# The attention output's normalization on GpSimd, a row copy in quad 15, and K's projection in two halves

### What does this kernel compute?

```python
h = _layernorm(x, axis=-1) * (1 + ca) + sa
x = x + ga * _L0_attn_ref(h, Wq, Wk, Wv)     # y = out + h; (y - mean) / sqrt(var + EPS) over (tokens, channels)
h = _layernorm(x, axis=-1) * (1 + cb) + sb
x = x + gb * _L0_ffn_ref(h, w1, b1, w2, b2, w3, b3, gate_w)   # top 2 of 8 experts
```

### What does the change do?

z, (y - mean) x scale, is computed by GpSimd for batches 0 to 13 instead of by ScalarE; the mean that is stored for them is already negated, therefore `add`. The second copy of a batch's rows is made by ScalarE in quad 15 instead of 12, and GpSimd waits for it ahead of the second group of scatters, not the first. K's projection, one product in quad 4, becomes two half products in quads 4 and 5, and h_turn, the transpose of x2's normalized rows, goes from quad 5 to quad 6.

```diff
--- before.py
+++ after.py
@@ -75,14 +75,14 @@
 def misc_uses(b):
 
     uses = [
-        (1, "max_rows", b - 1, 1), (5, "h_turn", b - 3, 0), (7, "logits", b - 3, 0), (13, "pos", b - 3, 0), (8, "mean", b - 2, 0),
+        (1, "max_rows", b - 1, 1), (6, "h_turn", b - 3, 0), (7, "logits", b - 3, 0), (13, "pos", b - 3, 0), (8, "mean", b - 2, 0),
         (9, "max_rows", b, 0), (11, "var", b - 2, 0), (15, "z_turn", b - 2, 0),
     ]
-    uses += [(q, what, b + 2, 0) for q, what in ((2, "x_turn"), (3, "q"), (4, "k"))]
+    uses += [(q, what, b + 2, 0) for q, what in ((2, "x_turn"), (3, "q"), (5, "k"))]
     uses += [(0, "v", b + 1, 0)]
     if b == 0:
         uses = [u for u in uses if u[2] == 0]
-        uses += [(q, what, 2, 0) for q, what in zip((1, 2, 4), FRONT)]
+        uses += [(q, what, 2, 0) for q, what in zip((1, 2, 5), FRONT)]
     if b == NB:
         uses = [u for u in uses if u[1] not in ("z_turn", "max_rows") or u[2] == b - 1]
         uses += [(2, "count", 0, 0), (3, "count", 1, 0)]
@@ -910,14 +910,16 @@
                 pool.wait_ge(s_f_mv, TT * (f + 1))
                 pool.tensor_scalar(f_ve[:], f_mv[:, :, 1], EPS, None, ALU.add).then_inc(s_f_ve, 1)
 
-            def y_move(b):
+            def y_center(b):
 
                 pool.wait_ge(s_y_rstd, b + 1)
                 if b:
                     pool.wait_ge(s_z, b)
                 pool.tensor_tensor(y_scale[:], mod[:, 2, b:b + 1], y_rstd[:], ALU.mult).then_inc(s_y_scale, 1)
                 pool.wait_ge(s_y_scale, b + 1)
-                pool.tensor_tensor(y_shift[:], y_mean[:], y_scale[:], ALU.mult).then_inc(s_y_shift, 1)
+                if b:
+                    pool.wait_ge(s_misc_full, misc_index("z_turn", b - 1) + 1)
+                pool.tensor_scalar(z[:], y[:], y_mean[:], y_scale[:], ALU.add, ALU.mult).then_inc(s_z, 1)
 
             def gap(f):
 
@@ -1090,11 +1092,13 @@
                 pool.tensor_copy(rows[:, par, :, :, AT_W], score[:]).then_inc(s_w_col, 1)
                 pool.wait_ge(s_slot, f + 1)
                 pool.wait_ge(s_w_col, f + 1)
-                pool.wait_ge(s_h_row, 2 * (f + 1))
+                pool.wait_ge(s_h_row, 2 * f + 1)
                 pool.wait_ge(s_token, 2 * (f + 1))
 
             def scatter(f, k):
 
+                if k == 1:
+                    pool.wait_ge(s_h_row, 2 * (f + 1))
                 for t in range(TT):
                     pool.indirect_dma_start(rows_dram, bass.IndirectOffsetOnAxis(ap=slot[:, k, t:t + 1], axis=0),
                                             rows[:, f % 2, k, t], None).then_inc(s_scattered[f % 2], DMA)
@@ -1147,7 +1151,7 @@
                 if has(b, 2, NB + 1):
                     y_power(b - 2)
                 if has(b, 2, NB - 1):
-                    y_move(b - 2)
+                    y_center(b - 2)
                 if has(b, 1, NB - 4):
                     x_rows(b + 3)
                 if b == NB:
@@ -1816,9 +1820,8 @@
 
             def end_z(b):
 
-                act.wait_ge(s_y_shift, b + 1 if b < NB - 1 else NB - 1)
-                if later(b):
-                    act.wait_ge(s_misc_full, misc_index("z_turn", b - 1) + 1)
+                act.wait_ge(s_y_shift, 1)
+                act.wait_ge(s_misc_full, misc_index("z_turn", b - 1) + 1)
                 act.activation(z[:], y[:], ACT.Identity, bias=y_shift[:], scale=y_scale[:]).then_inc(s_z, 1)
 
             def y_sum_all(b):
@@ -1887,8 +1890,6 @@
                 def before(r):
                     if r == 13 and has(b, 1, WCOPY):
                         expert_first(b - 1)
-                    if r == 14 and has(b, 2, NB - 1):
-                        end_z(b - 2)
                     if r == 10 and has(b, 3, NB):
                         front_gap(b - 3)
 
@@ -1900,7 +1901,7 @@
                         y_sum_all(b - 2)
                     if r == 10 and has(b, 2, NB - 1):
                         y_squares(b - 2)
-                    if r == 12 and has(b, 3, NB):
+                    if r == 15 and has(b, 3, NB):
                         row_copy(b - 3)
                     done = r - 1 + QUADS - LAG
                     if 1 <= r <= LAG + 1 and done % 4 == 0 and has(b, 1, NB):
@@ -2010,6 +2011,15 @@
             for j in range(6):
                 ins = pe.matmul(bank[0][:, j * NB:(j + 1) * NB], wmod_sb[:, j], c_silu[:], start=True, stop=True)
             ins.then_inc(s_mod_mm, 1)
+            def first_keys(b):
+
+                pe.wait_ge(s_misc_read, misc_index("k", b))
+                pe.matmul(misc[:, 0:S // 2], wk_sb[:], hT[:, 0:S // 2], start=True, stop=True)
+
+            def last_keys(b):
+
+                pe.matmul(misc[:, S // 2:S], wk_sb[:], hT[:, S // 2:S], start=True, stop=True).then_inc(s_misc_full, 1)
+
             def fill(what, b, g=0):
 
                 n = misc_index(what, b, g)
@@ -2132,7 +2142,12 @@
                             pass_b(b, r - LAG, h)
                         if h == 1:
                             for q, what, ub, g in misc_uses(b):
-                                if q == r:
+                                if what == "k":
+                                    if q == r + 1:
+                                        first_keys(ub)
+                                    if q == r:
+                                        last_keys(ub)
+                                elif q == r:
                                     fill(what, ub, g)
                     if b == NB and r == LAG - 2:
                         pe.wait_ge(s_max, NB * STEPS)
```

### What does the profiler show before the change?

The page is one execution under the profiler, slowest core; times in us unless marked ns, Lnnn a source line. Parts: engine busy times, 40 slices in busy tenths (PEclk is TensorE's granted clock), DMA queues, the critical chain, the costliest instruction groups (busy, mean ns, idle before and its releaser), DMA issues. The chain is left out here.

```text
span 1077.6 us, 19369 instructions
## 1 busy us (share of the span) xinstructions
PE 948.9 (88%) x5725; PEld 362.9 (34%) x5725; DVE 899.9 (84%) x1891; ACT 815.1 (76%) x1563; POOL 725.5 (67%) x1198
## 2 busy tenths in 40 slices
PE   4699898999999999999999999889798998799970
PEld 2112122222222222222222222222135775577640
DVE  5797999998999999999999999999646767355766
ACT  2127898998889998999989999889676786477630
POOL 4853143877878778787787876665747677777761
PEclk9998999999999999999999999999799999899995
DMA  9859768756668567675676756631334445354546
GB/s 217 138 140 226 140 190 158 150 153 119 180 130 160 143 128 184 130 156 153 124 184 129 160 139 127 165 85 49 90 109 103 149 150 164 118 153 156 174 157 248
DMA packets 367832, 159.68 MB, mean 148 GB/s; under 512 B 289248, under 2 KB 332144, under 8 KB 364016
## 3 DMA queue, kind: packets, MB, share of 16 engines
q1 hardware_dynamic: 347376, 122.06, 50.7%
q0 software_dynamic: 11136, 19.61, 5.5%
q10 hardware_dynamic: 9216, 16.78, 4.5%
HBM read 87.85 MB, written 71.82 MB: 148 GB/s over the span
## 5 line engine op out<-in xcount | busy, mean ns | idle before, releaser
L1292 DVE TENSOR_REDUCE neg_max<-bank 128x1 f32<-128x512 f32 x1024 | 641.5, 681 | 40.5 <-PE bank L2071 35.2
L1848 ACT ACTIVATE probs<-bank 128x512 f32<-128x512 f32 x1024 | 545.7, 610 | 71.4 <-PE bank L2083 69.1
L2071 PE MATMUL bank<-Kt,Qt 48*128 48x512 bf16 x1024 | 336.6, 398 | 41.6 <-DVE neg_max L1292 31.8
L2083 PE MATMUL bank<-Qt,Kt 51*128 51x512 bf16 x1024 | 331.1, 392 | 7.9 <-ACT probs L1848 5.7
L2096 PE MATMUL bank<-probs,Vt 128*16 128x512 f32 x2048 | 275.4, 610 | 0.0
L2071 PEld LDWEIGHTS bank<-Kt,Qt 48*128 48x128 bf16 x1024 | 73.4, 94 | 374.0 <-DVE neg_max L1292 328.1
L1183 POOL DMA_INDIRECT y_dram<-y_rows,row_in x156 | 153.0, 981 | 58.3 <-issue 44.2
L1099 POOL DMA_INDIRECT rows_dram<-rows,slot x128 | 129.3, 1010 | 49.4 <-issue 35.2
L1974 ACT ACTIVATE probs<-bank,w3b_cur 128x512 f32<-128x512 f32 x78 | 53.5, 688 | 57.4 <-PE bank L2121 57.4
L1726 DVE SCALAR_TENSOR_TENSOR probs<-bank,w3b_cur,probs 128x512 f32<-128x512 f32 x78 | 58.3, 749 | 38.9 <-ACT probs L1974 38.2
L2083 PEld LDWEIGHTS bank<-Qt,Kt 51*128 51x128 bf16 x1024 | 74.5, 94 | 42.1 <-ACT probs L1848 34.1
(11 more groups left out here) (254 smaller groups left out, 1237.6 us busy)
## 6 DMA issues: line engine op xcount, KB each, us to landing
o_dram<-o_sb ACTq DMA_DIRECT2D x64, 256.0 KB, 2.7
row_in<-rows_dram SPq DMA_DIRECT2D x39, 260.0 KB, 2.9
Qt<-q_dram SPq DMA_DIRECT2D x64, 128.0 KB
Kt<-k_dram SPq DMA_DIRECT2D x64, 128.0 KB
y_in<-y_dram SPq DMA_DIRECT2D x16, 512.0 KB, 4.6
q_dram<-q_parts SPq DMA_DIRECT2D x48, 128.0 KB, 4.9
k_dram<-k_parts SPq DMA_DIRECT2D x48, 128.0 KB, 5.8
rows_dram<-rows SPq DMA_DIRECT2D x4, 1040.0 KB, 5.3
```

Of the source, the lines that this page charges most:

```text
L1292: dve.tensor_reduce(neg_max[:, side, a, col:col + 1], score_a[m % 3][:], AX_X, ALU.max, negate=True).then_inc(s_max, 1)
L1848: act.activation(probs[:, 4 * (j % 2) + (k ^ 1)], score_b[n % 3][:], ACT.Exp).then_inc(s_exp, 1)
L2071: pe.matmul(score_a[m % 3][:], Qt[b % BUFS][first:first + ROWS, n, P * c:P * c + P], Kt[b % BUFS][first:first + ROWS, n], start=True, stop ...
L2083: pe.matmul(score_b[m % 3][:], Kt[b % BUFS][first:first + ROWS + PARTS, n, P * c:P * c + P], Qt[b % BUFS][first:first + ROWS + PARTS, n], ...
```

### What were the times without the change?

| what | value |
|---|---|
| median of three runs | 1076.61 us (1074.5 to 1076.93) |
| the profiled execution | 1079.33 us, its span 1077.6 us |
| busy share TensorE, VectorE, ScalarE, GpSimd | 88%, 84%, 76%, 67% |
| row maximum (L1292, VectorE), 1024 of them | 641.5 us, 681 ns each |
| exponential (L1848, ScalarE), 1024 of them | 545.7 us, 610 ns each |
| busy between 380 and 420 us: TensorE, VectorE, ScalarE, GpSimd | 38.11, 38.94, 35.84, 31.14 us of 40 |
| z on ScalarE (L1822), one | 0.88 us |

### What was predicted before the run?

VectorE was taken to set the pace, 44.64 us a full stage. K's projection and h_turn save 0.35 us in 11 stages, 3.9 us, z and copy about nothing: 1076.6 - 3.9 = 1072.7, said as 1072.5 us, between 1067 and 1079.

### Did it help?

Run time went down by 0.64%.

| kernel | median | ratio to before, 95% interval |
|---|---|---|
| before (6 runs) | 1075.99 us | |
| changed (6 runs, 1066.26 to 1072.3) | 1070.23 us | 0.9936 [0.9919, 0.9953] |

The change makes the kernel 0.64% faster, 6.9 us by the ratio (5.8 us between the two medians; the changed kernel's own runs lie 6 us apart). The profiled execution took 1072.09 us, its span is 1070.3 us.

What follows compares the result with a forecast made beforehand.

Steps and rivals of the forecast that it cites:

- K's part: Quads 4 to 6: spreading K's projection over two quads and moving h_turn saves 0.35 us a stage in 11 stages, 3.9 us.
- a part that was put at nothing: Quad 12: taking the row copy off ScalarE's early quads was said to give about nothing.
- The step that failed: Quad 14: VectorE's 0.37 us idle time stays, as TensorE's pos product and values cause it, not ScalarE's z.
- z itself: ScalarE's early quads: taking 0.88 us of z off them was said to give about nothing.
- ScalarE catches up by itself: After z, ScalarE was said to recover unaided, so z does not cause quad 14's idle time.
- the listed idle times of VectorE: Quads 5 to 8: 0.64 us of VectorE idle from late score products should shrink, the last 0.24 us least.
- GpSimd's slack: GpSimd's 1.81 us wait for pos pays for z's 2.09 us less the dropped shift product; places start 0.1 to 0.2 us late.
- The way in which the change could have lost: Quad 9: z over 2.09 us makes its transpose hold TensorE, 0.3 us a stage over 13 stages, 1080 us; slower: 0.18.

### Why was the prediction right, and where its sum was short?

The direction and the range held (1072.5 us with 1067 to 1079 was said, 1070.23 us was measured), but the sum was put together wrongly: 0.35 us a stage was expected, all of it from K's projection, and it was 0.71 us, most of it from elsewhere. That the time lay close to the forecast is in part luck: K's part came out smaller than said, and a part that was put at nothing was the largest.

The weight load of pass B's fourth score product in quad 13, in the kernel before and in the changed one:

```profile
442.79 0.09 PEld L2083 LDWEIGHTS bank<-Qt,Kt 51*128 51x128 bf16 x1 [0.39 <-ACT probs L1848]
```

```profile
434.75 0.09 PEld L2093 LDWEIGHTS bank<-Qt,Kt 51*128 51x128 bf16 x1
```

- **Main cause: the row copy on ScalarE left quad 12.** Moving this copy alone to quad 15 took the kernel from 1077.52 to 1072.85 us (ratio 0.9955) and a full stage from 44.64 to 44.27 us; putting it back into quad 12 of the changed kernel brought the stage from 43.93 back to 44.26 us; and moving it alone one quad forward, to quad 11, helped as much as quad 15 (44.26 us, ratio 0.9956). In quad 12 the row copy and the output copy, each 0.5 us from its start to the next exponential's, made the exponentials late. In quad 13 a pass B weight load waited 0.39 us for one of them, the pass A product behind it came 1.78 us after the one ahead instead of 1.45 us, and VectorE stood for 0.37 us at quad 14.
- **The step that failed** is "the idle time of quad 14 stays: it comes from TensorE's pos product and values, not from ScalarE's z", with "taking z, and the copy in quad 12, off ScalarE's early quads gives about nothing" behind it. That z was not the cause of those 0.37 us is right: with z alone on GpSimd the 0.37 us stayed. That pos and the values were enough to cause it is wrong: they were unchanged in every kernel, and the pause was gone with the copy in quad 11 or 15. The matmul rows of the kernel before list no wait at this place; it stands at the weight load shown above.
- **z itself was put at nothing, and gives 0.16 us a stage** when it moves alone (44.64 to 44.47 us; 1075.24 against 1077.52 us, ratio 0.9986, an interval that reaches 1). "ScalarE catches up by itself" is not quite so within quad 14. With z on ScalarE the weight load of pass B's fourth product in that quad came 0.17 us behind that of pass A (445.43 and 445.26 us); with the copy alone moved it was 0.13 us, and with z on GpSimd both came together. The trace does not name what released it, but the 0.17 and 0.13 us match what z gives alone (0.16 us) and beside the moved copy (0.12 us). So copy and z together give 0.49 us, a little less than 0.37 + 0.16.
- **K's two halves and h_turn: right in kind, 0.22 us and not 0.35 us a stage**, 1074.43 against 1077.52 us when done alone (ratio 0.9973). Two terms were off. A half was taken at 0.56 us and takes 0.70 us; by the starts of the products behind them, two halves cost TensorE 1.26 us where the whole cost 1.06 us. And the listed idle times of VectorE, 0.64 us, did not shrink but moved (0.62 us after). From the last step of quad 3 to the third step of quad 7 the reductions take 9.94 us (409.62 to 419.56) where they took 10.15 us (417.07 to 427.22). TensorE's timeline shows the same 0.21 us: from the first product of quad 4 to that of quad 8 it took 11.29 us before (417.03 to 428.32) and 11.08 us after (409.58 to 420.66). In the kernel before quad 6 had no small product, and TensorE waited for VectorE there (0.20 us are listed). Quad 6 took 2.48 us, where the same products without a small one need some 2.06 us, an estimate from their starts in quad 4 of the changed kernel. So some 0.42 us were lost there; h_turn now fills them, and no wait of TensorE is listed in quads 4 to 7. Less the 0.20 us that the split costs, this is the 0.22 us. By this working the gain is h_turn's move and not the split; no run has the one without the other, so that is not shown.
- **GpSimd's slack: right.** z there was priced at 2.09 us and took 0.77 us, but even with subtract in place of add, which makes it 2.08 us and uses up the whole wait for pos, a full stage took 43.93 us. The way in which the change could have lost, a late split of the maxima for the transpose in quad 9, exists but is small: two stages of the changed kernel's trace took 44.20 us, with 0.27 us more between the mean and pos, and TensorE's waits for the split add up to 2.6 us between 150 and 745 us (0.2 us before). One stage of the kernel before has 0.29 us more there too, so not all of this is new. With K's part alone the waits are 2.4 us and with z alone 0.6 us, so they come with K's part rather than with z.
- **The parts nearly add up by the stage, less so in time:** 0.37 (copy) + 0.16 (z) + 0.22 (K) = 0.75 us against 0.71 us a stage, but 0.45% + 0.14% + 0.27% = 0.86% against the measured 0.64%. Each of these has an interval of some 0.15% to either side. In the two profiled executions the 11 stages that have both K and h_turn gave 8.8 us and the stretch ahead of them 2.8 us, and the last stage of the attention part took 3.9 us more, at a mean granted clock of 0.76 instead of 0.81. The sum of the prediction had neither the stretch ahead nor the clock.

The Trainium skill's "Perfetto Trace Analysis", section "Optimizing Scalar/DVE Operations", says that where ScalarE or VectorE aren't saturated but cause bubbles on other engines, breaking up their instructions may let work finish sooner. The case that it names is what this trace shows: ScalarE was busy for 35.84 of 40 us in the kernel before and still held TensorE for 0.39 us in quad 13. Whether breaking up helps no run here shows; the instruction was moved instead.

### What carries over to other kernels?

An engine with 10% of its time free is not free at every point: two short inserts near each other can exceed what the buffers bridge. Here that was two copies of 0.5 us in one quad of ScalarE, right ahead of a quad in which TensorE has an insert of its own. For a pause of the pace-setting engine, follow the producer back through its weight loads as well as its matmuls, before the cause is put down to the work that is visibly there. Moving an insert by a single quad was worth more here (0.38 us a stage) than taking another off the engine altogether (0.16 us), and one insert at a time is a cheap thing to test. A place in which two engines wait for each other in turn, as in quads 5 to 7 here, may gain from moving work into the quad that has none, even when the work as such grows (no run here has the move alone).

### What was not expected of the hardware?

- On GpSimd the same tensor_scalar over 128x512 f32 with two per-partition operands takes 0.77 us with add and mult and 2.08 us with subtract and mult; with only that operation changed, the median of all 14 went from 767 to 2085 ns. A sign folded into the stored mean, so that add can be used, saves 1.3 us of GpSimd's time.
- A half of K's product (256 columns) took 0.70 us, the whole (512 columns) 1.12 us: 63% and not 50%. By the start of the next product it is 0.63 and 1.06 us, 59%.
- The last stage of the attention part took from 52.55 us at a mean granted clock of 0.84 to 57.14 us at 0.76 over eight traces, a difference as large as most of the effects measured here.
